# A four-part two-layer model on one core: the first projections, three stage seams and the recursion levels of the recurrent layer rewritten

## The chip, the cores and the metric

The kernel is one program on one core of a Trainium2 chip. The time is device microseconds (us) of one execution. Every engine (TensorE = PE, VectorE = DVE, ScalarE = ACT, GpSimd = POOL, SyncE = SP) runs its own instruction stream in order; they meet only at semaphores.

## The reference, cut to what matters

Input x is 4 batches x 512 tokens x 256 channels, all in float32. Four parts follow, each added to x after a layer norm:

```python
x = x + attn0(layernorm(x))   # 32 heads of 8, 8 key/value heads, rotary, causal softmax
x = x + moe0(layernorm(x))    # 8 experts, 2 per token, 640 wide, and 2 shared ones
x = x + rwkv(layernorm(x))    # 4 heads of 64
x = x + moe1(layernorm(x))    # 16 experts, 2 per token, 176 wide, and a shared one
```

The part that most of the change is in is the recurrence of `rwkv`. For each head, with the receptance r, key k, value v and decay d in (0,1) of every token (all of 64 channels):

```python
def step(S, inp):
    r_t, k_t, v_t, d_t = inp
    kv = k_t[..., :, None] * v_t[..., None, :]
    y = jnp.einsum('bhj,bhji->bhi', r_t, S + u[None, :, :, None] * kv)
    return (d_t[..., None] * S + kv, y)
```

## The kernel before, in words

The program is a row of blocks. All engines enter a block together and leave it together: at its end every engine drains and a barrier follows (its lines are the `Block()` ends, L698 and L1047 among them), often with an instruction range that clears semaphores, and with `raise_all` (L75 to L80), which raises the new ones and is a barrier too.

- Masks and loads, then `ln0` (L83): SyncE loads the input and weights, VectorE takes the statistics of 16 tiles of 128 tokens, and one square root serves all.
- `attention_projections` (L164): 8 units of 2 tiles. VectorE normalises (L212), TensorE turns and projects (L291, L300), VectorE rotates queries and keys (L226, L230, L234) and splits each float32 into three bfloat16 parts (copy L245, remainder L247, twice each; ScalarE writes the last part, L273). The units run in a hardware loop over batches.
- `attention_groups` (L331) and `attention_output`: 32 groups, not touched, but for a mask that no group reads.
- `moe` twice. `moe_shared_and_routing` (L692) ends with shared experts in a loop over 4 blocks of 512 tokens; behind them VectorE makes the table of tokens (L939 to L942) and GpSimd starts the first 4 gathers with it (`gather`, L687). `moe_routed` (L1043) runs 39 tiles for the first model part and 47 for the last: gather, three products, and a scatter by GpSimd of each result row to DRAM.
- `rwkv` (L1361). It first adds the routed rows of `moe0` to x: `combine(b)` (L1544 to L1551) waits for the pair of rows of every token of batch b, read back from DRAM by SyncE (L1439). Batch 0 comes ahead of everything, batches 1 to 3 between the first steps.
  Then each batch has a `front` (mixing, projections, decay) and a `back`. The string `WEAVE` sets for all engines alike in which order steps of `back(b)` and `front(b + 1)` alternate: F F F B F, then seven B, and so on. The first B and the next six are the seven levels (block sizes h = 1, 2, 4 ... 64), the eighth turns the keys.

A level builds the products of receptances and keys within 128 tokens whose distance crosses blocks of h. Channels lie on partitions: 256 channels are two halves q, and a half holds two heads, on partitions 0 to 63 and 64 to 127. The receptances `R` are kept twice per half, one copy for each head with zeros on the other head's partitions, so that a 128-row product gives one head alone. In each level and for each q:

- TensorE (L1934) multiplies, for 4 tiles t of tokens, `K` (128x128, loaded as weights) with the later halves of both copies (128 columns) into a bank named ("a", n, q);
- VectorE scales R of the upper head by the decay of the earlier half block (L1647, 64 partitions x 256), then K by the decay of the later one (L1649, 128 x 256), then makes the block decays `tot` of the next level (L1654), and copies the level's entries to `A` under a mask (L1661, 128 x 512);
- GpSimd scales R of the lower head (L1512, 64 x 256).

The next level's product of the same q waits for the three scalings. A float32 product is two instructions of each kind, weight load and matmul, in the trace.

Of the kernel before, what the change touches and what calls it, by code (L numbers as in the profile page):

```python
# [39 lines left out]
UP = 1  # L40
# [123 lines left out]
def attention_projections(nc, X, W, consts, ln, heads, values):  # L164

    mean_var, rstd = ln["mean_var"], ln["rstd"]
    ident, cos, sin = consts["ident"], consts["cos"], consts["sin"]  # L170
    NX = QKH * HD
    parts = heads[:].rearrange("p g n -> p (g n)").bitcast(BF16).rearrange(
        "p (b v t h k c) -> p b v t h k c", b=B, v=NKV, h=REP + 1, t=ST, k=PARTS)
    vals = values[:].rearrange("p (b v) t c -> p b v t c", b=B)[:, :, :, :, 0:HD]
    with ExitStack() as stack:
        shop = Shop(nc, stack, "proj_")
        sb, ps, sem = shop.sb, shop.ps, shop.sem
        xn = sb("xn", [P, ST, D])
        xT = sb("xT", [P, ST, D])
        rope_tmp = sb("rope_tmp", [P, ST, 2, NX])  # L180
        qk = sb("qk", [P, ST, NX])
        rest = sb("rest", [P, ST, 2, NX])
        bank_x = [ps(f"bank_x{i}", [P, S]) for i in range(ST)]
        bank_p = [ps(f"bank_p{i}", [P, S]) for i in range(ST)]
        names = ["xn_made", "xT_psum", "xT_made", "qkv_psum", "rope_made", "v_made", "split_made", "last_made"]
        s = {n: sem(n) for n in names}
        columns = sem("columns")
        raise_all(nc, s.values())
        block = stack.enter_context(nc.Block())

        @block.gpsimd
        def _(pool):
            pool.memset(values[:], 0.0).then_inc(columns, 1)
            pool.wait_ge(columns, 1)
            pool.memset(values[:, :, :, HD:HD + 1], 1.0).then_inc(columns, 1)
        ROPE, SPLIT = 4, 4

        def part_of(b, t, k):
            if isinstance(b, int):
                return parts[:, b, :, t, :, k, :]  # L200
            return parts[:, bass.ds(b, 1), :, t, :, k, :].rearrange("p a v h c -> p (a v) h c")
# [3 lines left out]

        @block.vector
        def _(dve):
            def normalise(b, half):
                for t in (2 * half, 2 * half + 1):
                    T = ST * b + t  # L210
                    after(dve, s["xT_psum"], T - ST + 1)
                    dve.tensor_scalar(xn[:, t, :], pick(X, T), mean_var[:, bass.ds(T, 1), 0],  # L212
                                      rstd[:, bass.ds(T, 1)], ALU.subtract, ALU.mult).then_inc(s["xn_made"], 1)

            def rotate_and_split(b, half):
                U = 2 * b + half
                two = [(q, 2 * half + q) for q in range(2)]
                after(dve, s["split_made"], 2 * SPLIT * (U - 1))
                after(dve, s["last_made"], 2 * (U - 1))
                for i in range(3):  # L220
                    for q, t in two:
                        if i == 0:
                            dve.wait_ge(s["qkv_psum"], UP + ST * b + t + 1)
                        x = bank_p[t][:, 0:NX]
                        if i == 0:
                            op = dve.tensor_tensor(rope_tmp[:, t, 0, :], x, cos[:, t, :], ALU.mult)  # L226
                        else:
                            crossed, pair, sn = (a.rearrange("p (n two) -> p two n", two=2)
                                                 for a in (rope_tmp[:, t, 1, :], x, sin[:, t, :]))
                            op = dve.tensor_tensor(crossed[:, i - 1, :], pair[:, 2 - i, :], sn[:, i - 1, :], ALU.mult)  # L230
                        op.then_inc(s["rope_made"], 1)
                for q, t in two:
                    dve.wait_ge(s["rope_made"], UP + 2 * ROPE * U + 5 + q)
                    dve.tensor_tensor(qk[:, t, :], rope_tmp[:, t, 0, :], rope_tmp[:, t, 1, :],  # L234
                                      ALU.add).then_inc(s["rope_made"], 1)
                for i in range(SPLIT):
                    k = i // 2
                    for q, t in two:
                        if i == 0:
                            dve.wait_ge(s["rope_made"], UP + 2 * ROPE * U + 7 + q)  # L240
                        else:
                            dve.wait_ge(s["split_made"], UP + 2 * SPLIT * U + 2 * i - 1 + q)
                        x = by_head(qk[:, t, :] if k == 0 else rest[:, t, 0, :])
                        if i % 2 == 0:
                            dve.tensor_copy(part_of(b, t, k), x).then_inc(s["split_made"], 1)  # L245
                        else:
                            dve.tensor_tensor(by_head(rest[:, t, k, :]), x, part_of(b, t, k),  # L247
                                              ALU.subtract).then_inc(s["split_made"], 1)

            pairs(dve, normalise, rotate_and_split)  # L250

        @block.scalar
        def _(act):
            act.preload_act_table(ACT.Exp)

            def xT_out(b, half):
                for t in (2 * half, 2 * half + 1):
                    T = ST * b + t
                    act.wait_ge(s["xT_psum"], UP + T + 1)
                    after(act, s["qkv_psum"], T - ST + 1)  # L260
                    act.activation(xT[:, t, :], bank_x[t][:, 0:D], ACT.Copy).then_inc(s["xT_made"], 1)
# [20 lines left out]
        def _(pe):  # L282
# [21 lines left out]
            def both(b, half):  # L304
                turn_rows(b, half)
                project(b, half)

            pairs(pe, both, lambda b, half: None)


# [1936 lines left out]
```

## Time and profile before

| | us |
|---|---|
| median of 3 runs | 1620.63 (1619.4 to 1621.54) |
| profiled execution, its own time | 1619.5 |
| its span, first to last instruction | 1617.8 |
| start to the first attention group | 69.5 |
| attention groups and output | 69.5 to 431 |
| first mixture: shared part, routed part | 431 to 675.7, 675.7 to 973.4 |
| recurrent layer | 973.4 to 1351 |
| last mixture | 1351 to 1617.8 |

The span is the sum of these stages, since each begins with a barrier. Inside a stage the question is which engine ends last at each step. PE is busy for 84% of the span, DVE 46%, ACT 30%, POOL 29%; the granted TensorE clock has a mean of 0.924.

### The profile page before, as it was taken

What the parts mean: (1) busy time and instruction counts of PE and PEld (TensorE: products, weight loads), DVE (VectorE), ACT (ScalarE), POOL (GpSimd) and SP (SyncE); (2) the same over time, 40 slices, a digit from 0 to 9 for tenths busy, and PEclk for the clock granted to TensorE, in tenths of its full rate; (3) what the DMA queues carried; (4) which work ended last, traced back from release to release, by engine and by line L of the source; (5) the groups of instructions that cost most, each with busy time, mean ns of one, the idle gap of its engine ahead of it and who ended that gap; (6) DMA issues with size and microseconds to landing.
All of it is one profiled execution on the core that took longest, in us unless ns stands there. A gap on an engine that the chain in (4) does not pass through costs nothing. (4 is left out here: it accounts for less than half of the span.)

```text
span 1617.8 us, 22496 instructions
## 1 busy us (share of the span) xinstructions
PE 1356.6 (84%) x6952; PEld 848.3 (52%) x6953; DVE 745.6 (46%) x1755; ACT 480.0 (30%) x1010; POOL 471.6 (29%) x619
## 2 busy tenths in 40 slices
PE   4499999998699999699999984888888766869992
PEld 2255555553446654466666651555555553436661
DVE  7667777773441111022222226476767665312224
ACT  2337677775211011012122111312131202013332
POOL 1013333332006000122222212233333311625773
PEclk9769999999999999899999996899999978989996
DMA  3122222210290000211111108000000004202235
GB/s 104 30 52 59 63 55 60 53 47 3 94 403 4 0 0 0 68 33 36 36 39 33 39 23 302 2 1 1 1 1 1 0 1 126 47 16 79 95 94 179
DMA packets 48267, 92.08 MB, mean 57 GB/s; under 512 B 12700, under 2 KB 25180, under 8 KB 46044
## 3 DMA queue, kind: packets, MB, share of 16 engines
q1 hardware_dynamic: 37884, 68.50, 13.4%
q0 software_dynamic: 10304, 22.59, 4.7%
q8 instruction: 42, 0.69, 0.2%
q14 instruction: 37, 0.30, 0.1%
HBM read 69.09 MB, written 21.97 MB: 56 GB/s over the span
## 5 line engine op out<-in xcount | busy, mean ns | idle before, releaser
L458 DVE TENSOR_REDUCE attn_neg<-attn_bank_s 128x1 f32<-128x384 f32 (+3 forms) x352 | 206.0, 636 | 89.5 <-PE attn_bank_s L531 82.4
L486 ACT ACTIVATE attn_PT<-attn_bank_e 128x512 f32<-128x512 f32 (+1 forms) x352 | 180.9, 564 | 93.6 <-PE attn_bank_e L545 80.9
L1224 PE MATMUL m0r_gu<-m0w_up,m0r_xgT 128*128 x468 | 175.7, 525 | 0.0
L529 PE MATMUL attn_bank_s<-attn_KT,attn_QT 72*128 72x384 bf16 (+3 forms) x512 | 144.2, 317 | 5.9 <-DMA attn_KT<-attn_q 5.9
L1010 PE MATMUL m0s_gu<-m0s_XT,m_w_shared_gu 128*128 (+1 forms) x320 | 140.5, 600 | 3.7 <-DMA m_w_shared_d<-m_shared_d 3.7
L687 POOL DMA_INDIRECT m_xg<-m_xn,m_token x86 | 82.8, 963 | 200.7 <-DVE m_token L942 164.0
L545 PE MATMUL attn_bank_e<-attn_QT,attn_KT 75*128 75x256 bf16 (+3 forms) x512 | 129.5, 307 | 1.7 <-DMA attn_QT<-attn_m 1.1
L1224 PEld LDWEIGHTS m0r_gu<-m0w_up,m0r_xgT 128*128 128x128 f32 x468 | 86.6, 192 | 77.7 <-issue 75.7
L426 POOL TENSOR_SCALAR_AFFINE_SELECT attn_PT<-attn_PT 128x512 f32<-128x512 f32 x128 | 81.4, 636 | 152.0 <-ACT attn_PT L486 152.0
L1184 DVE TENSOR_TENSOR m0r_h<-m0r_silu,m0r_gu 128x640 f32<-128x640 f32 x39 | 32.0, 821 | 186.7 <-ACT m0r_silu L1151 186.7
L531 PE MATMUL attn_bank_s<-maskq,identb 128*128 128x128 bf16 x512 | 104.3, 228 | 0.0
L1010 PEld LDWEIGHTS m0s_gu<-m0s_XT,m_w_shared_gu 128*128 128x128 f32 x320 | 61.5, 193 | 79.6 <-issue 75.5
L1113 POOL DMA_INDIRECT m_y<-m0r_y,m_row x39 | 38.4, 984 | 206.5 <-ACT m0r_y L1159 206.5
L1934 PE MATMUL rwkv_bank<-rwkv_R,rwkv_K 128*128 128x128 f32 x448 | 71.2, 314 | 28.2 <-DVE rwkv_K L1649 28.1
L561 PE MATMUL attn_bank_o<-attn_PT,attn_values 128*32 128x512 f32 (+3 forms) x1024 | 91.4, 451 | 0.9 <-ACT attn_PT L486 0.7
L1934 PEld LDWEIGHTS rwkv_bank<-rwkv_R,rwkv_K 128*128 128x128 f32 x448 | 63.4, 219 | 37.4 <-issue 37.2
L1512 POOL TENSOR_TENSOR rwkv_R<-rwkv_R,rwkv_tot 64x256 f32<-64x256 f32 x56 | 47.8, 858 | 111.8 <-PE rwkv_bank L1934 111.8
L969 ACT ACTIVATE m0s_silu<-m0s_gu 128x512 f32<-128x512 f32 x40 | 23.9, 597 | 175.5 <-PE m0s_gu L1010 175.5
L914 DVE TENSOR_TENSOR m0s_work<-m0s_silu,m0s_gu 128x512 f32<-128x512 f32 x40 | 27.5, 687 | 103.6 <-ACT m0s_silu L969 103.6
L1019 PE MATMUL m0s_ybank<-m_w_shared_d,m0s_work 128*128 128x256 f32 x320 | 70.1, 380 | 6.0 <-DVE m0s_work L914 6.0
L529 PEld LDWEIGHTS attn_bank_s<-attn_KT,attn_QT 72*128 72x128 bf16 x512 | 51.8, 101 | 44.3 <-DVE attn_neg L458 33.2
L1492 POOL TENSOR_TENSOR rwkv_xf<-rwkv_tmp,rwkv_xs 128x512 f32<-128x512 f32 x40 | 48.2, 1223 | 89.4 <-DVE rwkv_tmp L1607 77.8
(308 smaller groups left out, 2327.0 us busy)
## 6 DMA issues: line engine op xcount, KB each, us to landing
m0w_up<-m_up SPq DMA_DIRECT2D x8, 1280.0 KB, 17.3
attn_QT<-attn_q SPq DMA_DIRECT2D x48, 192.0 KB
m1w_up<-m_up SPq DMA_DIRECT2D x4, 1408.0 KB, 15.0
m1r_pair<-m_y SPq DMA_DIRECT2D x16, 256.0 KB, 4.1
attn_q<-attn_SQ SPq DMA_DIRECT2D x16, 240.0 KB, 2.4
m_w_down_early<-m_down SPq DMA_DIRECT2D x4, 768.0 KB, 27.0
m_w_down_early<-m_down SPq DMA_DIRECT2D x4, 704.0 KB
m_w_shared_gu<-m_shared_gu SPq DMA_DIRECT2D x2, 1280.0 KB, 7.2
```

The source lines that it names most:

```text
L426: pool.affine_select(diagonal, diagonal, [[0, REP], [1, P]], ALU.is_ge, zero, base=0, channel_multiplier=-1).then_inc(s["p_masked"], 1)
L458: dve.tensor_reduce(neg[:, g % 2].rearrange("p (a i) -> p a i", i=ST)[:, a0:a1, i], by_head(bank_s[at % BANKS_S], a1 - a0, (i + 1) * P), A ...
L486: act.activation(PT[:, (ST * g + j) % PTS, a0 * width:a1 * width], bank_e[at % BANKS_E][:, 0:(a1 - a0) * width], ACT.Exp, scale=SCALE).the ...
L529: pe.matmul(bank[:, at0:at0 + width], QT[0:STACK, m % RING, a, half, i * P:(i + 1) * P], KT[0:STACK, m % RING, half, 0:width], start=True, ...
L531: mm = pe.matmul(bank[:, at0 + width - P:at0 + width], identb[:], maskq[:], start=False, stop=True)
L545: mm = pe.matmul(bank[:, at0:at0 + width], KT[:, m % RING, half, j * P:(j + 1) * P], QT[:, m % RING, a, half, j * P:S], start=True, stop=True)
L561: mm = pe.matmul(bank_o[32 * a:32 * a + 32, n * P:S], values[:, g, n, :], PT[:, (ST * g + n) % PTS, a * width:(a + 1) * width], start=n == ...
L687: pool.indirect_dma_start(out=route["xg"][:, j % AHEAD, :], out_offset=None, in_=d["xn"], in_offset=bass.IndirectOffsetOnAxis(route["token ...
L1010: mm = pe.matmul(gu[0:n, 2 * (c % 2) + half, :], wgu[:, dc, col:col + n], rhs, start=dc == 0, stop=dc == DC - 1)
L1019: mm = pe.matmul(ybank[t % 2][:, 0:D], hT[0:n, c, t * P:(t + 1) * P], wd[0:n, c, :], start=c == 0, stop=c == NS - 1)
L1224: mm = pe.matmul(gu[:, i, 0:n], xgT[:, u % 2, c * P:(c + 1) * P], W["up"][:, bass.ds(e, 1), c, col:col + n].rearrange("p a n -> p (a n)"), ...
L1934: mm = pe.matmul(bank[:, t * P:(t + 1) * P], K[:, q, t * P:(t + 1) * P], right, start=True, stop=True)
```

## The change

1. *Beginning.* The mask block and the `ln0` block are gone. The first block of the program is `attention_projections`, with its own loads in the order batch 0 of x, identity, projection weights, cosines, sines, batches 1 to 3, mask, output weights. Statistics, variance, square root and reciprocal are made batch by batch between the units. The loop is written out. The first two bfloat16 parts are now copied by ScalarE, the last remainder is written by VectorE straight as the third part; the remainder of unit U is taken after the rotation of unit U + 1, the last part one unit later still.
2. *Shared to routed, both mixtures.* The last of the 4 blocks is taken out of VectorE's loop, and the token table is made behind its first chunk.
3. *Routed to recurrent.* `combine(0)` with its loads, statistics, root and reciprocal moves into the end of `moe_routed` (class `FirstSums`); the recurrent block starts with the weights for the mixing (12 loads) and then loads the rows of batches 1 to 3. The root of batches 1 to 3 moves behind the gates of batch 0. TensorE and VectorE wait for 2 of the loads first, for the rest later.
4. *Levels.* R is kept once (`[P, DC, ST, P]`). Products run per head on 64 partitions, 64 columns each, into one bank for each head `a` of both q. VectorE scales all of R (L1647's successor, 128 x 256), GpSimd all of K. The masked copy is one for each head, over both q. `state` is kept for both heads with zeros on the other's partitions (256 elements instead of 128); R is copied from PSUM by one activation for each q instead of two.

```diff
+            statistics(0)
+            normalise(0)
+            for U in range(UNITS2 + 2):
+                if U + 1 < UNITS2:
+                    if (U + 1) % 2 == 0:
+                        normalise(U + 1)
+                    else:
+                        normalise(U + 1)
+                        if U // 2 + 1 < B:
+                            statistics(U // 2 + 1)
+                if U < UNITS2:
+                    rotate(U)
...
+                if 0 <= U - 1 < UNITS2:
+                    first_rest(U - 1)
+                if 0 <= U - 2 < UNITS2:
+                    last_part(U - 2)
...
+            for c, (_, rows_n) in enumerate(m.shared_chunks):
+                chunk(B - 1, c, rows_n)
+                if c == 0:
+                    dve.wait_ge(s["rows_back"], UP + 16)
+                    dve.tensor_copy(route["row"][:], rowback[:]).then_inc(s["row_made"], 1)
...
+            if out_view is None:
+                ahead.load(sp, 0, [pair[:, t, :] for t in range(ST)])
...
+            else:
+                ahead.combine(dve, 0)
+                ahead.variances(dve, 0, 1)
+                ahead.deviations(dve, 0, 1)
...
-            for i in range(2):
-                pool.memset(Rs[i][:], 0.0).then_inc(s["zeros"], 1)
             pool.memset(A[:], 0.0).then_inc(s["zeros"], 1)
+            pool.memset(state[:], 0.0).then_inc(s["zeros"], 1)
...
 (GpSimd, levels)
                     for q in range(DC):
                         m = DC * (NL * b + n) + q
-                        filled(pool, b, ("a", n, q))
+                        if q == 0:
+                            pool.wait_ge(s["half_read"], UP + PAIR * (NL * b + n + 1))
+                        else:
+                            for a in range(PAIR):
+                                filled(pool, b, ("a", n, a))
...
-                        v = r_halves(R, bottom, q, 1, h)
-                        pool.tensor_tensor(v, v, block_totals(tot, bottom, 64, q, n, 0, h),
-                                           ALU.mult).then_inc(s["rr_made"], 1)
+                        v = K[:, q, :].rearrange("p (t n two i) -> p t n two i", t=ST, two=2, i=h)[:, :, :, 0, :]
+                        pool.tensor_tensor(v, v, block_totals(tot, q, n, 1, h), ALU.mult).then_inc(s["kl_made"], 1)
...
 (VectorE, levels)
-                        v = r_halves(R, top, q, 0, h)
-                        dve.tensor_tensor(v, v, block_totals(tot, top, 64, q, n, 0, h), ALU.mult).then_inc(s["rl_made"], 1)
-                        v = K[:, q, :].rearrange("p (t n two i) -> p t n two i", t=ST, two=2, i=h)[:, :, :, 0, :]
-                        dve.tensor_tensor(v, v, block_totals(tot, full, P, q, n, 1, h), ALU.mult).then_inc(s["kl_made"], 1)
+                        v = later_halves(R, q, h)
+                        dve.tensor_tensor(v, v, block_totals(tot, q, n, 0, h), ALU.mult).then_inc(s["rl_made"], 1)
...
+                    for a in range(PAIR):
+                        key = ("a", n, a)
+                        if n:
+                            read(dve, b, ("a", n - 1, a))
+                        out = A[:, :, :, a, :].rearrange("p q t (n two i) -> p (q t) n two i", two=2, i=h)[:, :, :, 1, :]
...
                         dve.copy_predicated(out, mask, data).then_inc(bk.reads(key), 1)
...
 (TensorE, levels)
                 for n, h in enumerate(LEVELS):
+                    banks = [start(b, ("a", n, a)) for a in range(PAIR)]
                     for q in range(DC):
...
                         for t in range(ST):
-                            right = R[:, q, t].rearrange("p a (n two i) -> p a n two i", two=2, i=h)[:, :, :, 1, :]
-                            mm = pe.matmul(bank[:, t * P:(t + 1) * P], K[:, q, t * P:(t + 1) * P], right,
-                                           start=True, stop=True)
-                        mm.then_inc(bk.fills(key), 1)
+                            for a in range(PAIR):
+                                rows = slice(RN * a, RN * (a + 1))
+                                right = R[rows, q, t].rearrange("p (n two i) -> p n two i", two=2, i=h)[:, :, 1, :]
+                                x = ST * q + t
+                                mm = pe.matmul(banks[a][:, RN * x:RN * (x + 1)], K[rows, q, t * P:(t + 1) * P], right,
+                                               start=True, stop=True)
+                                if t == ST - 1:
+                                    mm.then_inc(bk.fills(("a", n, a)) if q else s["half_read"], 1)
```

## Rows read from the trace of the kernel before

**Rows 1.** Busy by stretch: length, PE, PEld, DVE, ACT, POOL, clock, DMA, GB/s

```profile
14.60:69.50 54.90, 33.90 (x96) 17.46 (x96) 49.38 (x144) 16.74 (x49) 3.86 (x3) 0.91 0.00 0
...
1121.50:1152.60 31.10, 22.48 (x126) 17.75 (x125) 30.33 (x59) 2.26 (x5) 13.10 (x14) 0.89 0.00 1
```

**Rows 2.** Timeline of the beginning: start us, length us, engine, line, idle before

```profile
22.59 0.49 DVE L226 TENSOR_TENSOR proj_rope_tmp<-proj_bank_p,cos 128x320 f32<-128x320 f32 x1 [3.26 <-PE proj_bank_p L300]
...
29.27 0.88 DVE L226 TENSOR_TENSOR proj_rope_tmp<-proj_bank_p,cos 128x320 f32<-128x320 f32 x2
...
31.80 0.55 DVE L245 CAST attn_heads<-proj_qk 128x320 f32 x2
...
34.99 0.88 DVE L226 TENSOR_TENSOR proj_rope_tmp<-proj_bank_p,cos 128x320 f32<-128x320 f32 x2
...
69.54 0.65 PE L568 MATMUL attn_bank_x<-identb,attn_heads 128*120 128x128 bf16 x4 [8.02 <-PEq L365]
```

**Rows 3.** DMA issues: count, KB each, us from issue to landing

```profile
sin<-c_sin SPq DMA_DIRECT2D x1, 640.0 KB, 9.6
```

**Rows 4.** Drains at block ends (ns min/median/max, first to last start), and timeline

```profile
L698 POOLq DRAIN  x2: 8236/8266/8297, 665.5 to 1443.0; - x2
...
L1047 POOLq DRAIN  x2: 7301/7349/7397, 964.6 to 1608.9; - x2
...
665.27 0.18 DVE L942 TENSOR_SCALAR m_token<-m0s_rowinit 128x39 int32<-128x39 int32 x1
...
675.91 0.66 PE L1212 MATMUL m0r_xbank<-ident,m_xg 128*128 128x128 f32 x2 [11.43 <-PEq L80]
```

**Rows 5.** Timeline of the recurrent block's start

```profile
973.43 1.17 POOL L2153 MEMSET rww_w<- 128x1280 f32 x1 [7.62 <-POOLq L80]
974.66 3.55 POOL L1467 MEMSET rwkv_R<- 128x2048 f32 x2
...
980.36 0.11 POOL L1470 MEMSET rwkv_xs<- 128x2 f32 x1
...
984.40 1.38 DVE L1580 TENSOR_SCALAR rwkv_xn<-X,mean_var,rstd 128x256 f32<-128x256 f32 x4
...
987.48 3.25 DVE L1544 SCALAR_TENSOR_TENSOR X<-rwkv_z,m_weight,X 128x256 f32<-128x256 f32 x8 [1.70 <-DMA rwkv_z<-m_y]
...
1013.83 6.36 PE L1832 MATMUL rwkv_bank<-rwkv_xf,rww_k 128*128 128x512 f32 x8 [3.32 <-ACT rwkv_xx L1754]
```

**Rows 6.** Timeline, levels of batch 1: h = 2 first, h = 32 first, h = 64 last

```profile
1130.49 0.42 DVE L1647 TENSOR_TENSOR rwkv_R<-rwkv_R,rwkv_tot 64x256 f32<-64x256 f32 x1
...
1146.66 0.91 POOL L1512 TENSOR_TENSOR rwkv_R<-rwkv_R,rwkv_tot 64x256 f32<-64x256 f32 x1 [0.87 <-PE rwkv_bank L1934]
1146.67 0.41 DVE L1649 TENSOR_TENSOR rwkv_K<-rwkv_K,rwkv_tot 128x256 f32<-128x256 f32 x1
1147.01 0.57 DVE L1654 TENSOR_TENSOR rwkv_tot<-rwkv_tot 128x8 f32<-128x8 f32 x1
...
1147.51 0.71 DVE L1661 COPY_PREDICATED rwkv_A<-rww_mask,rwkv_bank 128x512 f32<-128x512 int32 x1
1148.12 0.40 DVE L1647 TENSOR_TENSOR rwkv_R<-rwkv_R,rwkv_tot 64x256 f32<-64x256 f32 x1
...
1152.34 0.14 DVE L1654 TENSOR_TENSOR rwkv_tot<-rwkv_tot 128x4 f32<-128x4 f32 x1
1152.41 0.72 DVE L1661 COPY_PREDICATED rwkv_A<-rww_mask,rwkv_bank 128x512 f32<-128x512 int32 x1
```

**Rows 7.** Groups by shape: count, busy us, mean ns of one, idle before

```profile
L1661 DVE COPY_PREDICATED rwkv_A<-rww_mask,rwkv_bank 128x512 f32<-128x512 int32 x56 | 48.6, 868 | 0.0
```

**Rows 8.** Timeline of PE: four column groups; two-column products; products of a level

```profile
201.79 0.85 PE L561 MATMUL attn_bank_o<-attn_PT,attn_values 128*32 128x384 f32 x8
...
1112.70 1.84 PE L1913 MATMUL rwkv_bank<-rww_heads,rwkv_xx 128*128 128x2 f32 x16
...
1147.23 1.13 PE L1934 MATMUL rwkv_bank<-rwkv_R,rwkv_K 128*128 128x128 f32 x8 [0.65 <-DVE rwkv_K L1649]
```

More of the change, by code:

```diff
@@ L186, in attention_projections, with tiles, part_of, by_head @@
         s = {n: sem(n) for n in names}
-        columns = sem("columns")
-        raise_all(nc, s.values())
         block = stack.enter_context(nc.Block())
+        def tiles(U):
+            return [(2 * U + q, (2 * U + q) % ST) for q in range(2)]
+        def part_of(T, k):
+            return parts[:, T // ST, :, T % ST, :, k, :]
+        def by_head(rows):
+            return rows.rearrange("p (v h c) -> p v h c", v=NKV, c=HD)
+        def free(engine, sem, n):
+            if n > 0:
+                engine.wait_ge(sem, n)
@@ L206, in _ @@
+            pool.wait_ge(s["columns"], 1)
+            pool.memset(values[:, :, :, HD:HD + 1], 1.0).then_inc(s["columns"], 1)
         @block.vector
         def _(dve):
[L208 to L248, printed above, removed]
@@ new lines, in normalise @@
+            def normalise(U):
+                b, half = divmod(U, 2)
+                if half == 0:
+                    dve.wait_ge(s["root_made"], b + 1)
+                    dve.reciprocal(rstd[:, ST * b:ST * (b + 1)], root[:, ST * b:ST * (b + 1)]).then_inc(s["rstd_made"], 1)
+                    dve.wait_ge(s["rstd_made"], b + 1)
+                for T, t in tiles(U):
+                    free(dve, s["xT_psum"], T - ST + 1)
+                    dve.tensor_scalar(xn[:, t, :], X[:, T, :], mean_var[:, T, 0:1], rstd[:, T:T + 1], ALU.subtract,
+                                      ALU.mult).then_inc(s["xn_made"], 1)
@@ L252, in _ @@
+            dve.wait_ge(s["masks_made"], 2)
+            dve.wait_ge(s["p2_made"], TILES)
         @block.scalar
         def _(act):
[L254 to L260, printed above, removed]
-                    act.activation(xT[:, t, :], bank_x[t][:, 0:D], ACT.Copy).then_inc(s["xT_made"], 1)
@@ L302, in project @@
                     mm.then_inc(s["qkv_psum"], 1)
[L304 to L308, printed above, removed]
+            turn_rows(0)
+            pe.wait_ge(W["attn_loaded"], 16)
+            for U in range(UNITS2):
+                if U + 1 < UNITS2:
+                    turn_rows(U + 1)
+                project(U)
 SLOT = [("E", 0, 0), ("T", 0, 6), ("S", 0, 2), ("E", 1, 0), ("C", 3, -1), ("S", 1, 2), ("E", 2, 0), ("S", 2, 2), ("M", 0, 1), ("L", 0, 5), ("L", 1, 4),
@@ L1057, in moe_routed @@
         y = sb("y", [P, AHEAD, D])
[L1058 removed]
+        pair = sb("pair", [P, PAIRS, 2 * D])
+        if out_view is None:
+            ahead = FirstSums(shop, X, W["dram"]["y"], route["weight"], ln)
         gu = ps("gu", [P, 3, 512])
```

395 lines of the change are left out of this document (223 added, 172 removed).

## The prediction

> **What bounds the kernel now.** I read the page's slices first, then cut the span at the barriers and asked for the busy time of each stretch, and then went through the timeline of the four stretches that the change touches. The stages follow one another behind barriers, so what a stage loses comes off the span.
>
> In the first projections VectorE is busy 49.4 of 54.9 us [rows 1]: it sets the pace, 5.72 us for each of the 8 units (29.27 to 34.99) [rows 2]. Between the shared and the routed part all engines stand still: GpSimd's drain at the end of the block lasts 8.2 to 8.3 us, twice, from 665.5 and from 1443.0 [rows 4]. In the recurrent layer the bound changes within a batch. In the seven levels it is VectorE, busy 30.3 of 31.1 us against PE's 22.5 [rows 1], and only one short step of the next batch's front runs between them. So the levels, four times some 31 us, are the place where work taken from VectorE shows in the span. The attention groups and routed tiles are PE's and are left alone.
>
> **Beginning.** Removed from VectorE's loop are two copies of a pair of tiles per unit. A pair takes 0.55 us and the next instruction starts 0.47 after it (31.80 in [rows 2] begins the first of them). A unit falls from 5.72 by 2 x 0.47 to 4.78, eight of them to 38.2. Statistics of batches 2 and 3 and three roots now lie between the units: per batch four statistics, each about as long as a 256-element instruction (0.34 from start to start, [rows 6]), four short ones and a variance, 1.85 as an estimate, so 3.7, and I add 0.6 for reciprocals and 0.4 for the mask copies: 42.9 us from the first rotation to the end. ScalarE gets two more copies per unit (it is busy 16.7 of 54.9 us [rows 1], so 8 x 0.9 more leaves room); two units of distance hide them. A tail of 1 us is left, since the last part waits for ScalarE.
> When does the first rotation start? Now at 22.59, having waited 3.26 us for PE. Two things are late next. The tables: sine, issued at 5.6, took 9.6 us to land behind 4 MB [rows 3]; it is issued at about 2.7 now behind 2.2 MB, so 8 to 12. The chain of batch 0 (load, statistics, root, normalise, turn, project): some 12.7. And VectorE takes the statistics of batch 1, behind that batch's load, before rotation 0. I take 13.7 (12 to 16). End: 13.7 + 42.9 + 1 = 57.6; the first group stands 1.3 behind the last rotation work now (68.2 to 69.54 [rows 2]), so 58. **-11.5 us** (-8 to -14).
>
> **Shared to routed.** The drain begins at 665.5 and ends at 673.7, although the token table is there at 665.45 [rows 4]: four gathers of GpSimd, 1.26 us apart, and 3.3 us after them. With the table made behind the first chunk of the last block, 15 to 40 us of PE work cover gathers and drain. What is late next is VectorE's last addition to x, at 665.1. The clearing and raising of semaphores stays. First routed product 675.91 less 8.2 to 8.6. The same at 1443.0. **-8.4 and -8.4** (together -14 to -19; at less than that, another engine's drain ends late).
>
> **Routed to recurrent.** GpSimd drains 7.3 us here too [rows 4], to 971.9, behind scatters that cannot move. The new work of batch 0 (read back about 5.4 us from the issue at 967.4, then the 5.5 us to its reciprocal) runs beside that drain but ends later, 978.3. The block then starts at about 979.9 instead of 973.4, 6.5 later. Inside, the memsets took 973.43 to 980.47, of which 3.55 for R go and 0.7 for `state` come [rows 5]: 4.3 us, so normalising starts at 984.2 instead of 984.40. Nothing is won there. The rows of batch 1 are issued behind 12 loads (about 6.3 us) and take 6 more: 992, where they were used at 987.48 [rows 5]. That is 4.6 us lost, on the path to `dx`. But the root for batches 1 to 3 no longer stands between Tanh and Exp: PE waited 3.32 us for ScalarE at 1013.83 and then ran k's 8 instructions in 6.36 us, half pace [rows 5]. Without that pause I expect full pace, 3.5. Late by 4.6, early by 3.3 less what is left of the wait, early by 2.9 for the pace: **-1** (-4 to +5).
>
> **Levels.** Now, from h = 2 to the end of h = 64: 1130.49 to 1153.13, 22.6 us for 12 steps (level and q) [rows 6]. One step at h = 32, by starts: K 0.34 (and R, 0.40 long like K, the same), block decays 0.50, masked copy 0.61; 1.79. The block decays need 0.14 alone (1152.34); at 1147.01 they take 0.57 and end with GpSimd's scaling (1146.66 + 0.91 = 1147.57). GpSimd in turn took 0.91, of which it stood behind K until 1147.08: 0.49 is its own. One waits for the other.
> The Trainium skill says the same against this change (SBUF — State Buffer, Who interferes with whom): a VectorE instruction with two SBUF inputs and a GpSimd one that reads SBUF exclude each other for a whole instruction. By it GpSimd's new scaling of K is not free where VectorE scales R; the rows above show that wait, and without it my 2.5 below would be 2.2.
> New level: R 2 x 0.33 (128 partitions instead of 64; K shows the same length for 128), decays 2 x 0.15, copies 2 x 0.61: 2.2 us of VectorE, and GpSimd 2 x 0.49 that need the SBUF turn, half of which falls into the copies, which don't wait (1147.51 starts as GpSimd ends, so this is my reading of their pace, not shown). I add 0.3: 2.5 per level. Bounds: 2.2, and 3.2 with both scalings of GpSimd wholly in front of VectorE. GpSimd on 128 instead of 64 partitions is not in these rows; between 0.49 and twice that I take 0.55, as its partitions work in parallel in every row. With h = 2 the masked copy is longer: 56 have a mean of 868 ns [rows 7]; at 0.70 for 40 of them the other 16 take 1.28, so the levels h = 1 and 2 cost 2 x 0.58 more, 3.7 for h = 2.
> Then 3.7 + 5 x 2.5 = 16.2 plus contention at h = 2 of 0.6: 16.8 against 22.6, **-5.8 per batch**. The level h = 1 gains about 1 on VectorE, but PE has front products behind it before h = 2 in three batches, so I count it once (+0 elsewhere). -23.2 - 1, -24.
>
> PE must keep up. Now 8 instructions of a step start 0.12 us apart ((1.13 - 0.27)/7) and 16 products of only two columns 0.106 apart ((1.84 - 0.25)/15) [rows 8]: with few columns the weight load is the pace. New: 16 instructions a step, 64 rows by 64 columns. One after the other that is 1.7 us a step, 3.4 a level, above 2.5; side by side in two halves 0.85, below it. The nearest row is the four-column-group product: 8 instructions of 384 columns in 0.85 us; two of them one behind the other would need 2 x 0.32 and the latency, all eight 2.6. Groups of columns do run side by side. Row halves are not in the trace; I take side by side.
> The Trainium skill has a figure for rows (TensorE: Matmul & The Clock Gate, Part 3: Packing small matmuls — row/col tiling): four row groups measured 3.07 times one. By that rate two halves would give about 1.1 us a step, an estimate from the page, still under VectorE's 2.5 a level; no run here shows it yet.
>
> `state` twice as wide costs 2 x 0.13 us per batch, **+1** in all. R's copies by ScalarE lie beside PE: 0.
>
> Sum: -11.5 - 16.8 - 1 - 24 + 1 = -52.3. From the profiled execution's own 1619.5 (1.1 under the median of 1620.6): 1567.2, as a median 1568.
>
> **Rivals.**
> *A. Row halves one after the other.* For: the weight load sets the pace [rows 8], and no row shows two loads side by side on different rows. Against: the column groups. Levels 2 to 7 become PE's: 6 x 3.45 = 20.7, 1.9 saved; but the first level, at half clock as the stretch's 0.89 suggests, grows by 16 x 0.24 = 3.8 in front of the front's products. +1.9 per batch, +8 in place of -24: 1600.
> *B. The seams close only in part.* For: loads decide the beginning, and the late rows of batch 1. Beginning -8, seams -13, recurrent start +5, levels -18: 1586. Against: the drains are plain rows.
> *C. Row halves drain.* If each product of a half ended before that of the other starts, a step costs 16 x 0.27 = 4.3, a level 8.7 instead of 3.8, 28 x 4.9 = +137: 1619.5 - 28 + 137 = 1728, slower. It decides from 4.8 us per level on, where the -28 of the rest is used up. Against: nothing like it between instructions of one mode in the rows.
> *D. The levels gain more* (2.2 each, h = 1 too): -34 and 1556.
>
> **How the numbers follow.** Forecast with its own spread (1556 to 1582) 0.68, A 0.16, B 0.09, C 0.04, rest 0.03 (D lies at the low end). The range takes A in: 1550 to 1600. A measurement here tells about 0.2% (3 us) from no change. Faster 0.95, same 0.01, slower 0.04.
>
> **What would show it.** First group at 58 (56 to 62). First routed product 8 us nearer to the last shared addition, in both mixtures. Recurrent normalising about 0.2 us from where it stood relative to the last scatter, `combine(1)` later. In the levels from h = 4 a period of 2.5 us, VectorE without pause, the products of both halves starting within nanoseconds of each other. Wrong if PE is busy without a gap there (A), if GpSimd's scaling of K takes over 0.8 us of its own, or if VectorE's masked copies grow with the new stride.

## The result, and the profile after

The changed kernel takes 1612.1 us (median of 7 runs, 1606.1 to 1613.0), the kernel before beside it 1619.4: a ratio of 0.995 [0.993, 0.996]. It is 7 us faster (0.5%, clear of the noise), where 52 were forecast, and the whole range (1550 to 1600) lies below it. The profiled execution's span is 1610.3 us against 1617.8.

Cut at the same places in both traces, the difference has a sign of its own in each stage:

| from ... to | before | after | difference | forecast |
|---|---|---|---|---|
| start ... first group of attention (first `attn_SQ` copy) | 70.80 | 81.95 | +11.2 | -11.5 |
| ... first routed product (`m0r_gu`) | 607.2 | 596.9 | -10.3 | -8.4 |
| ... normalising of batch 0 (`rwkv_xn`) | 306.4 | 306.9 | +0.5 | 0 |
| ... first product of a level | 55.2 | 54.5 | -0.6 | -1 |
| ... last product of a level, four batches | 268.3 | 267.7 | -0.6 | -23 |
| ... end of the last `m1s_work` in the second shared part | 128.6 | 130.4 | +1.9 | 0 |
| ... first product of the second routed part (`m1r_gu`) | 18.1 | 9.3 | -8.7 | -8.4 |
| ... end | 163.3 | 162.6 | -0.7 | 0 |

(About 2 us of the second row lie in the attention; from the last shared addition to the first turned rows of the routed part it was 11.3 us, 664.63 to 675.91, and is 2.95, 673.80 to 676.75.) So the seams closed as forecast, the beginning went the other way by as much as it should have given, and the levels gave next to nothing. The kernel is faster at all only because the seams gave 17 us and the beginning took 11.

**The beginning.** Instructions of VectorE, TensorE and ScalarE in the timeline of the changed kernel; the figure in brackets is the idle time before one and what ended it:

```profile
14.15 0.49 DVE L258 TENSOR_TENSOR proj_turned<-proj_bank_p,cos 128x320 f32<-128x320 f32 x1
...
35.32 0.74 DVE L248 TENSOR_SCALAR proj_xn<-X,mean_var,rstd 128x256 f32<-128x256 f32 x2
35.79 1.12 PE L355 MATMUL proj_bank_x<-ident,proj_xn 128*128 128x128 f32 x4 [3.99 <-DVE proj_xn L248]
36.52 0.81 ACT L317 ACTIVATE proj_xT<-proj_bank_x 128x256 f32<-128x256 f32 x2 [1.48 <-PE proj_bank_x L355]
36.70 5.29 PE L363 MATMUL proj_bank_p<-wqkv,proj_xT 128*128 128x384 f32 x8
39.51 0.49 DVE L258 TENSOR_TENSOR proj_turned<-proj_bank_p,cos 128x320 f32<-128x320 f32 x1 [3.45 <-PE proj_bank_p L363]
...
42.03 0.49 DVE L258 TENSOR_TENSOR proj_turned<-proj_bank_p,cos 128x320 f32<-128x320 f32 x1 [1.57 <-PE proj_bank_p L363]
...
49.16 0.49 DVE L258 TENSOR_TENSOR proj_turned<-proj_bank_p,cos 128x320 f32<-128x320 f32 x1 [1.32 <-PE proj_bank_p L363]
...
57.33 0.49 DVE L258 TENSOR_TENSOR proj_turned<-proj_bank_p,cos 128x320 f32<-128x320 f32 x1 [2.66 <-PE proj_bank_p L363]
...
66.93 0.49 DVE L258 TENSOR_TENSOR proj_turned<-proj_bank_p,cos 128x320 f32<-128x320 f32 x1 [3.44 <-PE proj_bank_p L363]
```

The first rotation stands at 14.15, where 13.7 was forecast. After it the units take 5.8 to 10.2 us. The one shown takes 9.65 (39.51 to 49.16), where 4.78 and 1.85 for the statistics that it holds make 6.6; one without statistics takes 9.60 (57.33 to 66.93) and not 4.78. The four lines in the middle say why: VectorE normalises the rows of the next unit (35.32), PE, which had been idle for 3.99 us, turns them, and only then projects the unit that VectorE wants to rotate; VectorE waits 3.45 and 1.57 us. PE runs that projection at half pace, having stood idle before it: 8 instructions in 5.29 us. In the kernel before, where the clock was full, they took 2.85 us, and they were done 1.8 us before VectorE rotated that unit at 29.27 [rows 2]:

```profile
24.59 2.85 PE L300 MATMUL proj_bank_p<-wqkv,proj_xT 128*128 128x384 f32 x8 [0.25 <-ACT proj_xT L261]
```

By stretch: VectorE was busy 49.38 of 54.9 us [rows 1] and is now busy 42.67 of 66.6, at a granted clock of 0.73 (columns as in [rows 1]: length, PE, PEld, DVE, ACT, POOL, clock).

```profile
14.00:80.60 66.60, 35.80 (x80) 19.25 (x80) 42.67 (x133) 20.02 (x63) 0.00 (x0) 0.73 0.00 1
...
1123.00:1152.70 29.70, 26.71 (x235) 22.02 (x233) 23.10 (x41) 1.83 (x5) 10.63 (x13) 0.63 0.00 1
```

**The levels.** The second line is batch 1's levels, from their first product to their last. The kernel before, cut in the same way:

```profile
1121.50:1150.10 28.60, 21.76 (x122) 17.30 (x120) 27.83 (x52) 1.77 (x4) 12.20 (x13) 0.88 0.00 1
```

VectorE did lose work: it is busy 23.1 us, where it was 27.8. But PE's busy time rose from 21.8 to 26.7, and the clock granted to it fell from 0.88 to 0.63. Cut finer, at the clock's own steps (sum and mean lines left out):

```profile
1123.90:1130.60 6.70, 5.95 (x28) 3.31 (x25) 6.67 (x9) 0.00 (x0) 2.23 (x2) 0.50 0.00 0
1130.70:1137.50 6.80, 5.87 (x69) 4.14 (x68) 4.35 (x7) 1.18 (x2) 2.80 (x4) 1.00 0.01 2
1137.60:1157.90 20.30, 18.88 (x139) 16.32 (x140) 14.70 (x32) 0.98 (x2) 6.94 (x10) 0.50 0.00 1
```

27 of these 34 us are at 0.5 (1.2 GHz). The timeline of PE and VectorE in the same stretch:

```profile
1132.52 2.00 PE L2031 MATMUL rwkv_bank<-rwkv_R,rwkv_K 64*128 64x64 f32 x32
...
1138.81 13.92 PE L2031 MATMUL rwkv_bank<-rwkv_R,rwkv_K 64*128 64x64 f32 x128 [1.90 <-DVE rwkv_R L1745]
```

```profile
1146.00 0.43 DVE L1745 TENSOR_TENSOR rwkv_R<-rwkv_R,rwkv_tot 128x256 f32<-128x256 f32 x1 [0.72 <-PE rwkv_bank L2031]
1146.04 0.87 POOL L1640 TENSOR_TENSOR rwkv_K<-rwkv_K,rwkv_tot 128x256 f32<-128x256 f32 x1 [1.13 <-PE rwkv_bank L2031]
...
1149.41 0.43 DVE L1745 TENSOR_TENSOR rwkv_R<-rwkv_R,rwkv_tot 128x256 f32<-128x256 f32 x1 [0.74 <-PE rwkv_bank L2031]
```

At full clock the 32 instructions of a level take 2.00 us; at half clock four levels are 13.92 us without a gap, 3.41 a level from start to start (1146.00 to 1149.41), and VectorE waits for PE in each step. In the single records of the level at 1132.52 the two row halves start 5 to 8 ns apart and the next pair 112 ns later; at half clock, from 1143.1 on, the halves start 40 ns apart and the pairs 213 ns. In the kernel before, single whole-row instructions start 112 ns apart (level at 1147.23). So the halves do run side by side; the clock halved their pace, and that of the front's products between them (8 of 512 columns at 1126.97 took 5.62 us; 3.82 before).

### The profile page after: what moved, and what is told of

Its sections match the earlier page's. It is cut to its first block and busy times, and to the rows that moved or that the text cites. A ratio compares the mean times of both kernels' runs of the same rounds, so it can differ in the third digit from the quotient of the medians.

```text
span 1610.3 us, 23005 instructions
## 1 busy us (share of the span) xinstructions
PE 1383.9 (86%) x7399; PEld 876.5 (54%) x7400; DVE 715.6 (44%) x1672; ACT 478.6 (30%) x1019; POOL 465.2 (29%) x618
## 5 line engine op out<-in xcount | busy, mean ns | idle before, releaser
L2031 PE MATMUL rwkv_bank<-rwkv_R,rwkv_K 64*128 64x64 f32 x896 | 86.1, 376 | 8.8 <-DVE rwkv_R L1745 7.8
L2031 PEld LDWEIGHTS rwkv_bank<-rwkv_R,rwkv_K 64*128 64x128 f32 x896 | 83.7, 287 | 13.4 <-issue 13.3
L1640 POOL TENSOR_TENSOR rwkv_K<-rwkv_K,rwkv_tot 128x256 f32<-128x256 f32 x56 | 45.0, 806 | 117.5 <-PE rwkv_bank L2031 117.4
L1278 ACT ACTIVATE m0r_silu<-m0r_gu 128x640 f32<-128x640 f32 x39 | 27.5, 704 | 154.9 <-PE m0r_gu L1357 154.9
## 6 DMA issues: line engine op xcount, KB each, us to landing
m0w_up<-m_up SPq DMA_DIRECT2D x8, 1280.0 KB, 16.7
m1w_up<-m_up SPq DMA_DIRECT2D x4, 1408.0 KB, 14.5
```

Of the source, the lines that this page charges most:

```text
L2031: mm = pe.matmul(banks[a][:, RN * x:RN * (x + 1)], K[rows, q, t * P:(t + 1) * P], right, start=True, stop=True)
```

## Experiments

First four kernels that each take the changed kernel as their base, to ask about the two stages alone. The medians of the kernel before were 1618.9, 1619.8 and 1617.7 in the three groups of runs.

**Order on TensorE.**

```diff
 for U in range(UNITS2):
+    project(U)
     if U + 1 < UNITS2:
         turn_rows(U + 1)
-    project(U)
```

> The changed kernel, but TensorE projects unit U before it turns the rows of unit U+1. Theory (the order on TensorE costs the beginning): project(U) no longer stands behind a turn that waits for VectorE's rows of U+1, so VectorE finds each unit's projections ready; the unit period falls from about 9 us to 5 to 5.5, the first group of attention starts at 57 to 62 us instead of 81.95, and the kernel takes 1612 - 22 = 1590 us (1586 to 1594). Rival (TensorE at half clock is too slow for a unit, or VectorE's own work is longer than forecast): the period stays above 8 us, the start stays above 75 us, 1605 to 1612 us.

Measured: 1589.3 us, ratio 0.982 [0.978, 0.986]; the first group's copy (`attn_SQ`) at 57.88 instead of 81.95. The timeline and the stretch of this kernel:

```profile
40.00 0.48 DVE L258 TENSOR_TENSOR proj_turned<-proj_bank_p,cos 128x320 f32<-128x320 f32 x1
...
44.77 0.48 DVE L258 TENSOR_TENSOR proj_turned<-proj_bank_p,cos 128x320 f32<-128x320 f32 x1
...
14.00:56.70 42.70, 27.07 (x81) 14.27 (x82) 41.44 (x132) 20.14 (x66) 0.11 (x1) 0.88 0.01 3
```

A unit without statistics takes 4.77 us, and VectorE is busy 41.4 of 42.7. The swap of two calls is worth 23 us by the medians and 24 in the beginning, and all of the beginning's loss was in it.

**Columns per product.** The row halves stay; 12 of the 16 products of a level also stream the 64 columns that they do not need, into the place of the product that follows, which writes over them. The other 4 keep their 64 columns. (The trace has two instructions for each product.)

```diff
-for t in range(ST):
+for t in reversed(range(ST)):
     for a in range(PAIR):
-        right = R[rows, q, t]...rearrange("p (n two i) -> p n two i")[:, :, 1, :]
-        mm = pe.matmul(banks[a][:, RN*x:RN*(x+1)], K[rows, q, ...], right, ...)
+        right = R[rows, q, t]...rearrange("p (n two i) -> p two n i")
+        low = 0 if t else 1
+        mm = pe.matmul(banks[a][:, RN*(x-1+low):RN*(x+1)], K[rows, q, ...], right[:, low:2], ...)
```

> The changed kernel, but in the levels 12 of 16 row-half products of a level stream 128 columns instead of 64 (the other 64 columns are not needed: the next product writes over them), with the same loads of weights and the same number of passes. Theory (the granted clock): the narrow row-half passes leave TensorE at half clock for 27 of 34 us of each batch's levels, and that ate the levels' gain; with twice the columns per load the granted clock in the levels goes from 0.6 to above 0.85, a pair of passes takes about 0.11 to 0.13 us instead of 0.2135, levels of a batch take 23 to 26 us instead of 29.6, and the kernel 1590 to 1602 us. Rival 1 (the clock falls because only half of the rows are in a pass, whatever its columns): clock stays near 0.6, 1612 to 1620 us. Rival 2 (the clock comes back, but two row halves with 128 columns each no longer run beside each other): pair at 0.21 us at full clock, 1608 to 1614 us.

Measured: 1583.3 us, 0.978 [0.974, 0.981], 29 us under the changed kernel and 7 below the range expected. 4.2 of these stand in the beginning, which the edit doesn't touch (`attn_SQ` at 77.74; the same code gave 81.95, 79.35 and 79.64 in other kernels), so some 25 are the edit's: 19 in the four batches' levels and 6 between them, which the expectation had not counted. The levels of batch 1 in this kernel, the stretch and then the timeline:

```profile
1112.80:1136.20 23.40, 19.43 (x234) 15.91 (x234) 22.11 (x40) 1.66 (x4) 9.89 (x13) 0.93 0.01 1
...
1126.77 2.00 PE L2032 MATMUL rwkv_bank<-rwkv_R,rwkv_K 64*128 64x128 f32 x32 [1.90 <-DVE rwkv_R L1745]
...
1131.88 0.41 DVE L1745 TENSOR_TENSOR rwkv_R<-rwkv_R,rwkv_tot 128x256 f32<-128x256 f32 x1
...
1133.51 0.40 DVE L1745 TENSOR_TENSOR rwkv_R<-rwkv_R,rwkv_tot 128x256 f32<-128x256 f32 x1
1133.81 0.67 POOL L1640 TENSOR_TENSOR rwkv_K<-rwkv_K,rwkv_tot 128x256 f32<-128x256 f32 x1 [0.33 <-PE rwkv_bank L2032]
1133.84 0.15 DVE L1749 TENSOR_TENSOR rwkv_tot<-rwkv_tot 128x8 f32<-128x8 f32 x1
1133.91 0.84 DVE L1745 TENSOR_TENSOR rwkv_R<-rwkv_R,rwkv_tot 128x256 f32<-128x256 f32 x1
1134.17 2.00 PE L2032 MATMUL rwkv_bank<-rwkv_R,rwkv_K 64*128 64x128 f32 x32 [0.50 <-DVE rwkv_R L1745]
...
1135.99 0.41 DVE L1745 TENSOR_TENSOR rwkv_R<-rwkv_R,rwkv_tot 128x256 f32<-128x256 f32 x1
```

The clock is back at 0.93, 32 instructions take the same 2.00 us as with 64 columns, VectorE is the bound again (22.1 of 23.4 us) and a level takes 2.48 us (1133.51 to 1135.99). Both rivals fell. A third one, that TensorE's pauses by themselves brought the clock down, falls here too. In the changed kernel the clock fell at 1137.5, inside a pause of 1.90 us before 1138.81; the wide kernel has the same pause of 1.90 us (before 1126.77), and its clock stayed full. Behind the levels of the last batch, where no front follows, the clock was still 0.5 for 34 us from 1283.6 on.

**The levels of before under the new beginning and seams.** R twice with zeros, whole rows, two heads in one product of 128 columns; GpSimd on R's lower half, VectorE on K; the state of before.

```diff
-Rs = [sb(f"R{i}", [P, DC, ST, P]) for i in range(2)]
+Rs = [sb(f"R{i}", [P, DC, ST, PAIR, P]) for i in range(2)]
...
-mm = pe.matmul(banks[a][...], K[rows, q, ...], right, ...)          # 16 instructions a step
+mm = pe.matmul(bank[:, t*P:(t+1)*P], K[:, q, ...], right, ...)      # 8 instructions a step
```

> The changed kernel with the levels (and the state) of the kernel before put back: R kept twice with zeros, whole-row products of two heads, GpSimd on R's lower half; the new beginning and both new seams stay. Theory (the levels' change gives what the clock takes): the same time within 3 us, 1609 to 1615 us, with the granted clock in the levels back at about 0.9. Rival (the levels' change did save about 20 us and something else ate it): 1630 us or more.

Measured: 1609.5 us, 0.994 [0.991, 0.997], within the range expected; the changed kernel was at 0.995. The levels of batch 1 in this trace, at a clock of 0.88:

```profile
1117.40:1145.60 28.20, 21.67 (x122) 16.97 (x120) 27.46 (x52) 1.73 (x4) 11.14 (x13) 0.88 0.00 1
```

The change of the levels, as it was made, is worth nothing; with the wider products it is worth 26 us (1609.5 to 1583.3).

**Both edits.** The order on TensorE and the wider products together.

> Both edits together: TensorE projects U before it turns U+1, and the row-half products stream 128 columns. If both theories hold, the gains lie in different stages and add: 1612 - 22 - 15 = 1575 us (1568 to 1582). If only the order holds 1588 to 1594; if neither, 1605 or more.

Measured: 1562.9 us, 0.965 [0.962, 0.968]. It is below the range expected (1568 to 1582), because that counted 15 us for the columns, where the run above gave 29. The two gains as measured, 23 and 29, do add: they would give 1560.5. 1562.9 lies 5 us beside the forecast of 1568 for the changed kernel.

Then four kernels that ask what is behind single terms.

**Rows or columns.** The changed kernel with whole-row products of 64 columns; it sums two heads instead of keeping them apart.

```diff
-rows = slice(RN * a, RN * (a + 1))
-right = R[rows, q, t]...; K[rows, q, t * P:(t + 1) * P]
+right = R[:, q, t]...;    K[:, q, t * P:(t + 1) * P]
```

> The changed kernel, but in the levels each of the 16 products uses all 128 rows of K and R (so it computes the sum of two heads and not one head's product) and still streams 64 columns. It asks whether the clock fell for the few rows or for the few columns behind each load. Theory (few columns per load): the granted clock of the levels stays at 0.5 to 0.6; the 32 passes of a level, now one after the other, take 0.21 us each, 6.8 us a level instead of 3.4, some 50 us a batch, 1612 + 80 = 1692 us (1670 to 1710). Rival (half of the rows): the clock comes back to above 0.85, a pass takes 0.106 to 0.11 us, 3.4 to 3.5 us a level as now, 1605 to 1625 us.

Measured, one run: 1662.9 us. The levels of batches 0 and 1 in this kernel, and TensorE's longest rows in the levels of batches 0 and 3:

```profile
1038.10:1073.40 35.30, 34.73 (x235) 30.05 (x235) 24.26 (x41) 3.03 (x5) 10.89 (x13) 0.83 0.00 0
1124.90:1172.00 47.10, 46.53 (x235) 42.41 (x234) 25.31 (x41) 1.73 (x4) 11.59 (x13) 0.61 0.00 1
...
1058.89 14.48 PE L2030 MATMUL rwkv_bank<-rwkv_R,rwkv_K 128*128 128x64 f32 x128 [0.57 <-DVE rwkv_R L1745]
...
1327.47 32.31 PE L2030 MATMUL rwkv_bank<-rwkv_R,rwkv_K 128*128 128x64 f32 x160 [0.82 <-DVE rwkv_R L1745]
```

In batch 1 PE is busy 46.5 of 47.1 us with all 128 rows in use, and the clock is 0.61, as with half of the rows; batches 2 and 3 show 0.61 and 0.63. In batch 3 it fell at 1329.7, 2.3 us into a run of products without a gap. So with 64 columns per load it can fall at either number of rows. It need not: in batch 0 the same products ran at full clock for 23 us, 14.48 of them without a gap, and what made that batch differ is not settled. The row at 1058.89 shows one thing more: whole-row instructions of 64 columns start 113 ns apart (14.48 us for 128), so 32 of them take 3.6 us, where 32 of the row halves take 2.00. The time came out lower than expected (1670 to 1710), since the clock was full for 10 us of each later batch's levels and for 23 of the first batch's.

**The token table late.** Base: the kernel with both edits; the table is made behind the last additions of the shared part, as before.

```diff
-if c == 0:                      # behind the first chunk of the last block
-    ... row, token ...
 for t in range(ST):
     add(ST * (B - 1) + t, t)
+... row, token ...
```

> The kernel with both edits (TensorE projects U before it turns U+1; 128 columns per row-half product), but in both mixtures the token table is made where the kernel before made it, behind the last additions of the shared part. Theory (the early table let the gathers and GpSimd's drain run beside TensorE): both seams open again by 8.4 to 9 us each, 1563 + 17.5 = 1580 us (1577 to 1584). Rival (the seams closed for another reason, e.g. the rearranged sums ahead): within 4 us of 1563.

Measured: 1577.5 us, 0.974 [0.971, 0.976], 14.5 more. From the end of the last `m0s_work` to the first turned rows of the routed part it takes 28.9 us (631.87 to 660.81) instead of 20.7 (632.37 to 653.02), and the second seam (to `m1r_gu`) 17.9 instead of 9.5: 16.7 in the two, of which the medians show 14.5. The theory holds.

**K on VectorE.** Base as above; GpSimd has nothing to do in the levels.

```diff
 dve.tensor_tensor(v, v, block_totals(tot, q, n, 0, h), ALU.mult).then_inc(s["rl_made"], 1)
+v = K[:, q, :]...[:, :, :, 0, :]
+dve.tensor_tensor(v, v, block_totals(tot, q, n, 1, h), ALU.mult).then_inc(s["kl_made"], 1)
...
-pool.tensor_tensor(v, v, block_totals(tot, q, n, 1, h), ALU.mult).then_inc(s["kl_made"], 1)
```

> The kernel with both edits, but VectorE scales K itself in the levels and GpSimd stays idle there. Theory (VectorE sets the level's period of 2.5 us): two more instructions of 0.33 us per level, less up to 0.3 us of waiting for GpSimd's turn at SBUF, so +0.36 to +0.66 per level, 28 of them: +10 to +18, 1573 to 1581 us. Rival (the exclusion between GpSimd and VectorE gives back all that the move saves): within 3 us of 1563.

Measured: 1560.4 us, 0.963 [0.960, 0.966]. The rival was right: no slower. Two neighbouring levels of this kernel:

```profile
1107.72 0.43 DVE L1726 TENSOR_TENSOR rwkv_R<-rwkv_R,rwkv_tot 128x256 f32<-128x256 f32 x1
1108.05 0.44 DVE L1730 TENSOR_TENSOR rwkv_K<-rwkv_K,rwkv_tot 128x256 f32<-128x256 f32 x1
1108.39 0.19 DVE L1732 TENSOR_TENSOR rwkv_tot<-rwkv_tot 128x16 f32<-128x16 f32 x1
...
1110.44 0.42 DVE L1726 TENSOR_TENSOR rwkv_R<-rwkv_R,rwkv_tot 128x256 f32<-128x256 f32 x1
```

A late level takes 2.72 us (1107.72 to 1110.44) against 2.48 with GpSimd, 0.24 more and not the 0.36 to 0.66 expected: with GpSimd at work VectorE's R takes 0.84 instead of 0.43 (1133.91 above; it ends at 1134.75, 0.27 behind GpSimd's K). At h = 2, where the masked copies are long, the level is shorter without GpSimd, 4.06 against 4.40. From the first scaling of h = 2 to the last masked copy batch 1 takes 17.9 us in both kernels, so what the late levels lose the early one gives back. Why it comes out so evenly is not settled; from product to product, batch 1's levels took 23.6 us here at a granted clock of 0.96 and 24.4 in its base at 0.89.

**Sums one step later.** Base as above; in front of batch 0, `dx` and `xx` first, then the sum of batch 1, and that of batch 2 behind the first mixing.

```diff
-if b == 0:
-    ahead.combine(dve, 1)
 ... dx, xx ...
 if b == 0:
-    ahead.combine(dve, 2)
+    ahead.combine(dve, 1)
```

> The kernel with both edits, and in the front of batch 0 the sums of batches 1 and 2 each stand one step later: dx and xx are made before the sum of batch 1, which waits for rows from memory until 993.5 us in the changed kernel while xs is there at 988.65. Theory (the chain of dx stands behind that wait): TensorE starts its first front products at about 991.5 instead of 1001.1 by that kernel's clock, of which the later sums of batch 2 take back some; 1563 - 6 = 1557 us (1554 to 1560). Rival (VectorE's amount of work up to the levels sets the time, the order doesn't matter): 1561 to 1565 us.

Measured: 1559.9 us, 0.962 [0.959, 0.966], at the edge between the two ranges; the intervals of it and of its base (0.965 [0.962, 0.968]) overlap. By the trace the first level stands 2.9 us nearer to the normalising (51.7 against 54.6), half of the 6 expected: `dx` begins 3.0 us behind the normalising instead of 12.5, but the later sums then stand in front of VectorE's mixings. The median's 3 us are too few to count on.

**All together, and the columns once more.** Order, wide products, K on VectorE and late sums in one kernel; beside it the same with `low = 1` throughout, so that all products have 64 columns.

> All that has helped or cost nothing, in one kernel: TensorE projects U before it turns U+1, 128 columns per row-half product, K scaled by VectorE, and the sums of batches 1 and 2 one step later in the front of batch 0. If the last two act in different stretches and add: 1562.9 - 2.5 - 3 = 1557.5 us (1553 to 1561). Rival (both were chance, within the measurement): 1561 to 1565 us.

> The kernel of the run beside it, but with all 16 products of a level at 64 columns again, so that the number of columns is the only difference. Theory (the granted clock follows the columns behind the loads, and the levels follow the clock): half clock in most of the levels, TensorE's 3.4 us a level as the bound, 25 to 29 us more than the run beside it, 1583 to 1586 us. Rival (with K on VectorE the level is VectorE's again at 2.55 us, and the narrow products find their way between): less than 10 us more.

Measured: 1560.1 us, 0.964 [0.963, 0.966], and 1585.6 us, 0.980 [0.979, 0.981]. 1560.1 lies inside the theory's range (1553 to 1561), but it is no better than either edit alone (1560.4, 1559.9), and its ratio's interval lies within that of their base: the last two edits don't add anything that can be measured. The columns alone are 25.5 us. Of the 25.9 between the two profiled executions 18.3 stand in the levels, 4.5 between them and 2.6 behind the last; 2 stand in the attention, which the edit doesn't touch. Batch 1's levels in the wide and in the narrow kernel:

```profile
1089.20:1113.10 23.90, 19.43 (x233) 15.84 (x232) 22.48 (x52) 1.69 (x4) 0.00 (x0) 0.93 0.01 2
```

```profile
1096.80:1126.00 29.20, 26.78 (x234) 22.04 (x233) 23.25 (x54) 1.68 (x4) 0.00 (x0) 0.63 0.01 1
```

The same VectorE work within 1 us, the same number of PE instructions, and 5.3 us between them. In all four batches the granted clock over the levels is 0.84 to 0.93 in the wide kernel and 0.59 to 0.63 in the narrow one.

## Why the prediction was wrong, step by step

**Beginning: the first failed step.** What it forecast for VectorE's own work was right: the first rotation (14.15 for 13.7), the unit without statistics (4.77 in the run with the order swapped, for 4.78), a unit with them 1.8 longer (28.43 to 35.00 there, for 1.85), the first group's first product (56.63 there, for 58; the sum's own terms, 57.6 and 1.3, make 58.9). What failed is the term 8 x 4.78, which puts VectorE's waits for PE at nothing, and the sentence behind it that two units of distance hide the copies. I had checked that distance for ScalarE's copies and not for PE, whose list in the changed code says `turn_rows(U + 1)` and then `project(U)`. The turn waits for rows that VectorE writes directly before it wants the projections of U, so turn and projection stood in VectorE's path in each unit, and the idle PE ran them at half clock. In the kernel before, PE projected a unit while VectorE was still at the last parts of the one before it [rows 2]. The forecast's "what would show it" (first group at 56 to 62) caught it at once: its first product stands at 80.69.

**Levels: the second failed step.** It is the line that sets PE's step at 0.85 us, from passes at 0.106 us. I took the pace from rows at full clock [rows 8] and took for granted that the stretch kept its 0.89 [rows 1]. The side-by-side halves, the doubtful part, came true, and a level needs 2.00 us of PE at full clock, 1.0 a step (0.85 forecast). The estimate from the Trainium skill (TensorE: Matmul & The Clock Gate, Part 3: Packing small matmuls — row/col tiling) was 1.1. VectorE's 2.5 per level came true too (2.48) once the clock was back. What I did not ask is what half as many columns behind each load do to the clock. At 0.5 PE needs 3.41 a level, 1.7 a step, and PE became the bound. (GpSimd's K took 0.62 us alone, for 0.55.) By the forecast's own cut, VectorE from h = 2 to the end of h = 64, batch 1 took 22.6 us before, 21.3 in the changed kernel and 16.9 with the wider products, for 16.8. That the columns brought the clock down here is shown by the runs that change nothing else; why one batch with 64 columns kept it (rows or columns, above) is open.

The Trainium skill (TensorE: Matmul & The Clock Gate, Part 1: The HAM clock gate) ties the slow state to an idle TensorE and asks for matmuls without gaps. This trace differs: from 1138.81 on PE ran 13.92 us without a gap and stayed at 1.2 GHz, and the same number of products, 12 of 16 of them with 128 columns, stayed at 2.4. By that rule the clock would have held in both; the measurement decides against it here.

**Rival A** forecast PE-bound levels of 3.45 us, 20.7 for six and about +1.9 per batch. Measured were 3.4 a level and 21.3 for the six; from first to last product batch 1 took 0.9 more (29.57 against 28.64), all four batches together 1.0 more, where A had 8. Its number per level is right and its mechanism wrong: the halves did not queue behind each other. The test I had set for it, "PE busy without a gap", could not tell the two apart; the starts of the halves and the granted clock do. A's own total of 1600 missed as well, by the beginning.

**Seams: right.** -8.3 and -8.7 for -8.4 each; the run with the late table confirms the cause. **Routed to recurrent: right.** Normalising at 985.8, 26.2 us behind the end of the last `m0r_gu` product (26.4 before); `combine(1)` at 993.5 for 992; k's products in 3.67 us at full pace for 3.5, the Tanh-to-Exp pause gone; +0.5 and -0.6 for 0 and -1. (The memsets' sum is 4.2 and not 4.3.) **Rival B** (beginning and seams in part, by late loads) found nothing in the traces: the seams closed in full, and the first rotation stood where forecast. **C** (drains between the halves) neither: their starts lie 5 to 40 ns apart. **Rival D**'s 1556 (its -34 would give 1557 to 1558) is 7 us under the repaired kernel's 1562.9, and its late levels took 2.48 us, not D's 2.2.

**A term that was not in the sum.** Between the levels of two batches the kernel before spends 53.1 us. The wide kernel spends 50.3 there; one place is the four front instructions right behind the levels, 3.18 us before (1153.16, at a granted clock of 0.59) and 1.88 now. I had counted 0. It makes up for levels that gave less than forecast: 112.5 us in four batches before, 93.0 with both edits, -19.5 for -24.

The sum, repaired, for the kernel with both edits: -12.9 for the beginning, -17 for the seams, -1, -19.5 for the levels and -7.7 between them is -58; measured with both edits: 1562.9 - 1618.9 = -56 by the medians, -61 by the profiled executions. That this lies so near the forecast of -52 is in part luck: the levels gave 4.5 less than forecast, and a term that the forecast had at nothing gave 7.7.

## What to carry to other kernels

When work is moved so that one engine's chain is said to be "two units ahead", write out every engine's own order of instructions for one period and look for an instruction that waits for the engine it is meant to feed; here two swapped calls were 23 us. When products are cut into narrower ones, forecast the time at both clocks and look at the granted clock first: here more columns behind the same loads, even useless ones, cost nothing and bought 25 us. A rival's number that comes out right is no proof of its mechanism; name beforehand the row that would tell it from the others.

## What the runs showed of the hardware

- Two products on different 64-row halves of the array run side by side. At full clock a pair starts every 112 ns, its halves 5 to 40 ns apart; 32 instructions take 2.00 us, with 64 columns as with 128 in 12 of 16 products. Whole-row instructions start 112 to 113 ns apart one by one, and 32 of them take 3.6 us.
- TensorE's clock can fall to 1.2 GHz (1329.7 in the kernel with whole rows), and stay there (13.92 us in the changed kernel), while the engine issues without a gap. With 64 columns per weight load it was 0.58 to 0.63 over the levels, with half or with all rows; with 128 in 12 of 16 products it was 0.84 to 1.00. One batch with whole rows and 64 columns had 0.83, so few columns do not always bring it down.
- GpSimd's scaling of 128 x 256 elements takes 0.62 us when it is alone and 0.87 when VectorE's scaling starts just before it (1146.04), and VectorE's takes 0.84 instead of 0.43 when GpSimd's starts just before it (1133.91). Moving the work from GpSimd to VectorE made no difference in the time (1562.9 and 1560.4).
